# Second cross attention of a fused gated block: head stacks of keys and queries copied through DRAM

## The chip, the cores and the metric

One Trainium2 chip, one core of it. The metric is device time in microseconds of one execution, lower is better; times are medians of several executions, and the profile is one execution recorded by the hardware profiler. TensorE is PE in the profile, VectorE is DVE, ScalarE is ACT, GpSimd is POOL and SyncE, which here only issues DMAs, is SP.

## The reference, cut to what matters

Two layers of a Flamingo-like block for 8 batches of 256 rows of 256 numbers: cross attention, mixture of experts, a second cross attention, a last linear layer. The change lies in the second layer:

```python
# x: (8, 256, 256), ctx: (8, 256, 256); H = 16 heads of DK = 16
xn = layernorm(x)
q, k, v = xn @ Wq + bq, ctx @ Wk + bk, ctx @ Wv + bv     # split into 16 heads
s = einsum('bhqd,bhkd->bhqk', q, k) / sqrt(DK) + rel_bias(rel, 256)
o = softmax(s) @ v
x = x + tanh(g_xattn[1]) * (o @ Wo + bo)
x = x + tanh(g_ffn[1]) * (layernorm(x) @ sign(weight).T)
```

`x` at its start holds the outputs of the experts: each row is a sum of four rows of a DRAM table `scratch_oe`, weighted by the router.

## The kernel before

The program has three phases: first cross attention (to about 440 us), experts (to about 700 us), and `xattn1`, the second cross attention with the last linear layer. Only `xattn1` and small pieces of the tables that it is given are touched.

`xattn1` runs over 8 batches in slots. A slot is the attention of batch b in 16 heads; in between the heads stand pieces for batch b+1 ("ahead": context, projections, head stacks) and batch b-1 ("behind": output projection, last layer). The order is written out by hand in `USES`: name of the piece, ahead or behind, the head after which TensorE makes it, which of three PSUM banks (`ps_work`) it fills, and its lag, which is how many heads later `take` empties the bank. Every engine walks through the same heads in its own fixed order and waits on semaphores; nothing is reordered at run time. Scores, turned probabilities and output sums have two PSUM buffers each.

One head costs TensorE two matmuls for scores (L2189) and four transposes of the probabilities (L2198, the "turn"); every fourth head it does 16 matmuls with the values (L2216). VectorE adds the relative bias and takes the row maximum (L1966, `bias`), ScalarE takes the exponentials (L2059), and one of the two copies the turned probabilities from PSUM (`copy_probs`): VectorE for the heads in `BY_DVE`, ScalarE for the others. TensorE is always two heads ahead with scores: at head 14 of slot b it starts scores(b+1, 0).

The projections q and k come out of TensorE in a (feature, row) layout, 16 features to a head. Scores want each head's features at the start of a 64-partition half, padded with zeros. To get there, TensorE multiplies q and k, each split into a high and a low part, with selection matrices `sel` (L2161): pieces q0 to q3 and k0 to k3, four matmuls each, each evicted by ScalarE (L2048) to `stacked`. The buffers `stacked` are double buffered by batch. `turned2`, `qk2` hold the high and low parts (`hi` by ScalarE, L2034 and L2039; `lo` by VectorE, L1915 and L1922).

VectorE also runs `front` (adds the residual, L1869, statistics, and the normalised rows `xn`, L1885) for batch b+1 at the heads `FRONT_AT`, and `late` (the same for x3, L1904 being `x3n`) for batch b-1 at `LATE_AT`. GpSimd does in every slot: `rstds` for b+1, `combine(b+2)` (multiplies gathered rows by weights, L1807, and adds them, L1809 and L1813), `gather(b+3)` (8 indirect DMAs, L1796), `rstds` for b-1 and `with_bias(b+1)` (L1826). `front` waits for `summed`, the end of combine. SP loads the context and stores the output, one DMA each per slot (L1752, L1756).

Ahead of slot 0 the same pieces are made for batch 0 and, as far as they don't depend on x, for batch 1 (`IN_FIRST`). The last gathered rows of the experts come late there, and x of batch 0 hangs on them.

## Time and profile before

| | us |
|---|---|
| median of 3 runs | 1037.27 (1032.02 to 1037.71) |
| profiled execution, its own time | 1040.8 |
| span of its trace | 1039.1 |
| TensorE matmuls busy | 952.7 (92%) |
| VectorE busy | 644.1 (62%) |
| ScalarE busy | 531.0 (51%) |
| GpSimd busy | 344.7 (33%) |
| mean granted TensorE clock | 0.964 |

Busy shares are averages over three unlike phases. Matmuls are pipelined: one of 0.28 us may start 0.12 us after the one before, so time on TensorE is read from the starts, not from durations. A clock of 1.00 is 2.4 GHz, 0.50 is 1.2 GHz.

### The profile page before, as it was taken

To read this page: it belongs to the slowest core of one execution; us is meant where nothing else is said; L and a number is where in the kernel's file an instruction comes from. 1 tells how busy PE (TensorE), PEld (TensorE's weight loads), DVE (VectorE), ACT (ScalarE), POOL (GpSimd) and SP (SyncE) were. 2 spreads that over 40 slices of the span, in tenths; PEclk is the share of its full clock that TensorE was granted. 3 is DMA by queue.
4 is the path that set the end of the run, shared out by engine and by line. 5 is a ranking of instruction groups with operands and counts; after the bars stand their busy time and mean duration, and the time that the engine had idled before them with its cause. 6 is when DMAs were issued, how large, how long until landed. Compare 5 with 4: busy or idle time off the path is not lost. (4 is left out here: it accounts for less than half of the span.)

```text
span 1039.1 us, 20326 instructions
## 1 busy us (share of the span) xinstructions
PE 952.7 (92%) x6614; PEld 750.5 (72%) x6614; DVE 644.1 (62%) x1826; ACT 531.0 (51%) x1013; POOL 344.7 (33%) x372
## 2 busy tenths in 40 slices
PE   1999999999999999778999999986799999999984
PEld 1876777777777755547999999975567777777763
DVE  4445566766666557674555655564458877787763
ACT  3455354444435332013565655632477678777771
POOL 1000103240404030263444444447845643731000
PEclk9999999999999999997999999998689999999997
DMA  7998011212112020275776667623111101100000
GB/s 248 104 231 306 21 42 37 68 51 53 63 40 83 1 83 1 71 277 167 222 206 207 211 211 221 204 79 102 41 52 42 54 29 50 50 20 10 8 3 21
DMA packets 83485, 103.68 MB, mean 100 GB/s; under 512 B 9808, under 2 KB 70768, under 8 KB 83424
## 3 DMA queue, kind: packets, MB, share of 16 engines
q1 hardware_dynamic: 66016, 76.06, 26.0%
q0 software_dynamic: 6144, 16.34, 4.9%
q10 hardware_dynamic: 11264, 10.49, 2.9%
q8 instruction: 35, 0.57, 0.2%
q14 instruction: 26, 0.21, 0.1%
HBM read 67.55 MB, written 35.76 MB: 99 GB/s over the span
## 5 line engine op out<-in xcount | busy, mean ns | idle before, releaser
L2059 ACT ACTIVATE area<-area,c_max_neg 128x256 f32<-128x256 f32 x256 | 116.4, 508 | 29.8 <-DVE c_max_neg L1966 27.9
L917 ACT ACTIVATE a_probs<-a_scores 128x1024 f32<-128x1024 f32 x64 | 65.5, 1024 | 119.7 <-PE a_pv L1064 98.1
L1966 DVE CUSTOM_DVE_ANT_0 area<-c_scores,rel_bias 128x256 f32<-128x256 f32 x256 | 97.2, 419 | 27.9 <-issue 13.3
L2198 PE MATMUL c_turn<-ident,area 128*128 128x128 f32 x512 | 88.1, 297 | 9.6 <-ACT area L2059 7.2
L726 DVE TENSOR_SCALAR a_probs<-a_probs 128x1024 f32<-128x1024 f32 x64 | 44.3, 692 | 82.2 <-ACT a_probs L917 81.3
L2198 PEld LDWEIGHTS c_turn<-ident,area 128*128 128x128 f32 x512 | 56.5, 146 | 38.3 <-issue 21.1
L1551 PE MATMUL m_h<-m_xeT_hi,m_w_hi 128*128 128x320 f32 x256 | 81.3, 317 | 2.7 <-DVE m_xeT_lo L1410 2.7
L1552 PE MATMUL m_h<-m_xeT_lo,m_w_hi 128*128 128x320 f32 x256 | 80.9, 316 | 0.0
L1553 PE MATMUL m_h<-m_xeT_hi,m_w_lo 128*128 128x320 f32 x256 | 80.7, 315 | 0.0
L1287 POOL TENSOR_TENSOR m_w_lo<-m_w,m_w_hi 128x512 fp32r<-128x512 f32 x32 | 41.3, 1291 | 118.5 <-ACT m_w_hi L1443 117.0
L375 POOL DMA_INDIRECT scratch_xe<-area,r_send_index x64 | 68.8, 1074 | 24.2 <-issue 17.3
L1050 PE MATMUL a_scores<-a_qT,a_kT 64*128 64x256 f32 x512 | 72.8, 402 | 0.3 <-ACT a_probs L917 0.3
L1064 PE MATMUL a_pv<-a_probs,a_v 128*64 128x256 f32 x512 | 69.4, 392 | 0.3 <-ACT a_oT L924 0.3
L2189 PE MATMUL c_scores<-c_kS,c_qS 64*128 64x256 f32 x256 | 66.1, 341 | 1.9 <-DVE c_max_neg L1966 1.0
L654 POOL TENSOR_TENSOR a_var_eps<-a_moments,eps 128x4 f32<-128x4 f32 (+1 forms) x16 | 4.6, 285 | 183.7 <-DVE a_moments L698 168.1
L1796 POOL DMA_INDIRECT area<-scratch_oe,c_index_now x56 | 54.1, 966 | 20.8 <-issue 14.9
L1050 PEld LDWEIGHTS a_scores<-a_qT,a_kT 64*128 64x128 f32 x512 | 45.6, 186 | 18.4 <-issue 12.5
L1349 DVE TENSOR_TENSOR m_w_lo<-m_w,m_w_hi 128x512 fp32r<-128x512 f32 x32 | 22.0, 691 | 58.2 <-ACT m_w_hi L1443 58.2
L1551 PE MATMUL m_out<-m_w_hi,m_e_gated_hi 128*128 128x256 f32 (+1 forms) x192 | 56.9, 296 | 0.6 <-DVE m_e_gated_lo L1414 0.6
L1819 POOL TENSOR_TENSOR c_var_eps<-c_moments,eps 128x2 f32<-128x2 f32 x16 | 3.2, 200 | 159.5 <-DVE c_moments L1899 79.8
L2071 ACT COPY c_pT<-c_turn 128x512 f32<-128x512 f32 x88 | 51.5, 585 | 9.0 <-PE c_turn L2198 8.5
L2189 PEld LDWEIGHTS c_scores<-c_kS,c_qS 64*128 64x128 f32 x256 | 39.3, 193 | 22.0 <-issue 7.5
(308 smaller groups left out, 2721.6 us busy)
## 6 DMA issues: line engine op xcount, KB each, us to landing
m_w<-in_L_ffn_w SPq DMA_DIRECT2D x96, 256.0 KB, 3.7
scratch_xe<-area SPq DMA_DIRECT2D x40, 256.0 KB, 3.4
m_xe<-scratch_xe SPq DMA_DIRECT2D x32, 256.0 KB, 2.6
scratch_oe<-m_oe ACTq DMA_DIRECT2D x32, 256.0 KB, 4.2
scratch_rel<-a_oT SPq DMA_DIRECT2D x1, 4088.0 KB
a_spread_own<-scratch_rinv SPq DMA_DIRECT2D x14, 256.0 KB, 4.0
rel_bias<-scratch_rel SPq DMA_DIRECT2D x1, 3072.0 KB, 14.6
x_all<-in_x SPq DMA_DIRECT2D x8, 256.0 KB, 3.2
```

Source lines behind the costliest of these rows:

```text
L375: self.nc.gpsimd.indirect_dma_start(out=scratch_xe, out_offset=bass.IndirectOffsetOnAxis(ap=self.send_index[p][:, t, k:k + 1], axis=0), in ...
L917: nc.scalar.activation(probs[:, g % 2], ps_scores[:, g % 2], ACT.Exp, scale=SC).then_inc(exp_ready, 1)
L1050: ins = nc.tensor.matmul(ps_scores[:, j % 2, h, t, :], qkT["k"][p][rows, j, t * P:(t + 1) * P], qkT["q"][p][rows, j, :], start=True, stop= ...
L1064: ins = nc.tensor.matmul(pair_o[h * D0:(h + 1) * D0, :], v_heads[b % 2][:, t, 2 * j + h, :], probs[:, j % 2, h, t, :], start=(t == 0), sto ...
L1551: nc.tensor.matmul(out, a[0], b[0], start=first, stop=False)
L1552: nc.tensor.matmul(out, a[0], b[1], start=False, stop=False)
L1553: return nc.tensor.matmul(out, a[1], b[0], start=False, stop=last)
L1796: nc.gpsimd.indirect_dma_start(out=rows[:, t, k, :], out_offset=None, in_=scratch_oe, in_offset=bass.IndirectOffsetOnAxis(ap=index_now[:, ...
L1966: nc.vector.tensor_tensor_reduce(s_neg[:, h % 2, t, :], ps_scores[:, h % 2, t, :], rel_bias[:, h, (1 - t) * P:(1 - t) * P + S], 1.0, 3.0e3 ...
L2059: nc.scalar.activation(probs[:, h % 2, t, :], s_neg[:, h % 2, t, :], ACT.Exp, bias=max_neg[:, h % 2, t:t + 1], scale=-1.0).then_inc(probs_ ...
L2189: ins = nc.tensor.matmul(ps_scores[:, h % 2, t, :], stacked["q"][p][at, m, t * P:(t + 1) * P], stacked["k"][p][at, m, :], start=True, stop ...
L2198: ins = nc.tensor.transpose(ps_turn[:, h % 2, tk, tq * P:(tq + 1) * P], probs[:, h % 2, tq, tk * P:(tk + 1) * P], ident[:])
```

## The change

The keys of all heads, and the queries of heads 8 to 15, are no longer stacked by selection products. ScalarE and VectorE evict q and k as before; then SP stores both parts to a DRAM table `scratch_parts`, waits for that, and reads back per head half and row block with eight DMAs (16 partitions, 1 KB runs) straight into `stacked`. Pieces k0 to k3, q2 and q3 leave `USES`; q0 and q1 stay. q moves from head 8 to 6, and ctx, k, x and q are emptied one head after they are made instead of two. VectorE copies the probabilities of 3 heads instead of 5. GpSimd gathers for b+2 early in the slot and combines at its end, after `x3n`; `LATE_AT` moves a head later. Scores of the next batch wait for `stacks_in` at head 14. The counting of `x2_ready` takes over what `combined` did.

```diff
-    BY_DVE = (1, 4, 7, 10, 13)
+    BY_DVE = (5, 8, 12)
...
-        USES = (("ctx", True, 0, 0, 2), ("oj0", False, 2, 1, 1), ("oj1", False, 3, 2, 1), ("k", True, 3, 0, 2), ("x", True, 4, 1, 2),
-                ("o", False, 5, 2, 1), ("k0", True, 6, 0, 2), ("y", False, 7, 1, 1), ("q", True, 8, 2, 2), ("k1", True, 9, 0, 2),
-                ("v", True, 10, 1, 2), ("q0", True, 11, 2, 2), ("q1", True, 12, 0, 2), ("x3", False, 12, 1, 1), ("k2", True, 13, 2, 2),
-                ("ff", False, 14, 0, 1), ("k3", True, 14, 1, 1), ("q2", True, 15, 2, 2), ("q3", True, 15, 1, 2))
+        USES = (("ctx", True, 0, 0, 1), ("oj0", False, 2, 1, 1), ("oj1", False, 3, 2, 1), ("k", True, 3, 0, 1), ("x", True, 4, 1, 1),
+                ("o", False, 5, 2, 1), ("q", True, 6, 0, 1), ("y", False, 7, 1, 1), ("q0", True, 8, 0, 2), ("v", True, 10, 2, 2),
+                ("q1", True, 11, 0, 2), ("x3", False, 12, 1, 1), ("ff", False, 14, 0, 1))
...
-        LATE_AT = (8, 9, 10)
+        LATE_AT = (9, 10, 11)
...
+            def stack(name, b, p, nth, emptied):
+                sp.wait_ge(bank_free[BANK[name]], emptied)
+                c0 = name == "q"
+                half = slice(P * c0, D)
+                lo = M // 2 * c0
+                n = "qk".index(name)
+                for part in range(2):
+                    sp.dma_start(scratch_parts[n, p, part, half].rearrange("(c r) s -> r c s", r=P), qk2[name][part][:, c0:C].bitcast(F32)).then_inc(parts_saved, 16)
+                sp.wait_ge(parts_saved, 32 * (nth + 1))
+                for h in range(2):
+                    for r in range(4):
+                        rows = scratch_parts[n, p, ORDER[name][r]].rearrange("(m h i) s -> h i m s", h=2, i=DK)[h, :, lo:M]
+                        at = 64 * h + DK * r
+                        sp.dma_start(stacked[name][p][at:at + DK, lo:M, :].bitcast(F32), rows).then_inc(stacks_in, 16)
...
+            def slot(b, p, loads, behind):
+                if loads:
+                    sp.wait_ge(ready["ctx"], b + 2)
+                    load(b + 2)
+                stack("k", b + 1, 1 - p, 2 * b + 2, NB * b + AHEAD - BEHIND + 1 + UPTO.index("k"))
+                stack("q", b + 1, 1 - p, 2 * b + 3, NB * b + AHEAD - BEHIND + 1 + UPTO.index("q"))
+                if behind:
+                    store(b - 1, 1 - p)
...
-            def slot(b, p, more, behind, combines, gathers):
+            def slot(b, p, more, behind, brings):
                 if more:
                     rstds(b + 1, 0)
-                if combines:
-                    combine(b + 2, p)
-                if gathers:
-                    gather(b + 3)
+                if brings:
+                    gather(b + 2)
                 if behind:
                     rstds(b - 1, 1)
                     pool.wait_ge(x3_ready, T * b)
                 if more:
                     with_bias(b + 1, 1 - p)
+                if brings:
+                    if behind:
+                        pool.wait_ge(x3n_ready, T * b)
+                    combine(b + 2, p)
...
+                    if not isinstance(b, int) or b > 1:
+                        act.wait_ge(parts_saved, 64 * b)
+                    elif b == 1:
+                        act.wait_ge(parts_saved, 32 if name == "k" else 96)
...
                             emptied("q0")
-                            emptied("k0")
+                            pe.wait_ge(stacks_in, 256 * (b + 2))
```

## Rows read from the trace of the kernel before

**Rows 1.** The chain that ended last: start us, us, what.
```profile
787.12 0.59 ACT c_oT_hi L2034
...
929.99 0.60 ACT c_oT_hi L2034
```

**Rows 2.** Windows: busy us and instructions by engine, clock, DMA share, GB/s.
```profile
core 0: us, PE busy (x) PEld busy (x) DVE busy (x) ACT busy (x) POOL busy (x), PEclk, DMA share, GB/s
852.00:887.70 35.70, 34.50 (x281) 27.22 (x281) 28.41 (x101) 27.19 (x62) 18.56 (x19) 1.00 0.15 44
```

**Rows 3.** Timeline of VectorE at head 3: start us, us, engine, line, what.
```profile
852.15 2.98 DVE L1885 TENSOR_SCALAR area<-area,c_moments,c_rstd 128x256 f32<-128x256 f32 x2
855.05 0.41 DVE L1966 CUSTOM_DVE_ANT_0 area<-c_scores,rel_bias 128x256 f32<-128x256 f32 x1
```

**Rows 4.** Timeline of GpSimd over the same stretch.
```profile
848.92 3.60 POOL L1807 TENSOR_TENSOR area<-area,c_weight_now 128x2048 f32<-128x2048 f32 x1 [0.16 <-POOL c_weight_now L1804]
852.60 2.38 POOL L1809 TENSOR_TENSOR area<-area 128x1024 f32<-128x1024 f32 x1
855.06 1.28 POOL L1813 TENSOR_TENSOR area<-area 128x512 f32<-128x512 f32 x1
```

**Rows 5.** Timeline of TensorE at selection products, heads 11 to 15.
```profile
871.06 0.36 PE L2161 MATMUL c_work<-c_q_hi,selq_hi 128*128 128x256 f32 x1
...
871.71 0.50 PE L2189 MATMUL c_scores<-c_kS,c_qS 64*128 64x256 f32 x2
872.14 0.66 PE L2198 MATMUL c_turn<-ident,area 128*128 128x128 f32 x4
...
878.02 0.28 PE L2161 MATMUL c_work<-c_k_hi,selk_hi 128*128 128x256 f32 x1
...
878.58 0.50 PE L2189 MATMUL c_scores<-c_kS,c_qS 64*128 64x256 f32 x2
...
879.42 0.37 PE L2161 MATMUL c_work<-c_q_hi,selq_hi 128*128 128x256 f32 x1
...
880.54 0.50 PE L2189 MATMUL c_scores<-c_kS,c_qS 64*128 64x256 f32 x2
```

**Rows 6.** Timeline of ScalarE around head 11.
```profile
871.10 0.91 ACT L2059 ACTIVATE area<-area,c_max_neg 128x256 f32<-128x256 f32 x2 [0.52 <-DVE c_max_neg L1966]
871.91 0.56 ACT L2071 COPY c_pT<-c_turn 128x512 f32<-128x512 f32 x1
872.39 0.91 ACT L2059 ACTIVATE area<-area,c_max_neg 128x256 f32<-128x256 f32 x2
```

**Rows 7.** Timelines of VectorE and GpSimd ahead of the slots.
```profile
716.05 0.84 DVE L2004 TENSOR_SCALAR area<-c_rows_first,row_weight 128x256 f32<-128x256 f32 x2
...
715.57 0.96 POOL L1796 DMA_INDIRECT area<-scratch_oe,c_index_now  x1 [0.30 <-issue]
```

**Rows 8.** Timeline of the queue of SyncE in the first cross attention.
```profile
331.44 2.37 SPq L605 DMA_DIRECT2D a_spread_own<-scratch_rinv  x4
```

**Rows 9.** DMA issues: count, KB each, median us to landing.
```profile
scratch_oe<-m_oe ACTq DMA_DIRECT2D x32, 256.0 KB, 4.2
...
out<-area SPq DMA_DIRECT2D x8, 256.0 KB, 2.2
```

**Rows 10.** Timelines of VectorE and TensorE ahead of slot 0.
```profile
731.93 0.88 DVE L1922 SCALAR_TENSOR_TENSOR c_q_lo<-c_work,b_neg,c_q_hi 128x256 fp32r<-128x256 f32 x2 [3.28 <-ACT c_q_hi L2039]
...
737.47 0.51 PE L2189 MATMUL c_scores<-c_kS,c_qS 64*128 64x256 f32 x4 [0.72 <-ACT c_qS L2048]
```

**Rows 11.** Windows of slot 0, and its first q projection on TensorE.
```profile
742.00:750.00 8.00, 8.00 (x32) 5.57 (x34) 5.35 (x23) 5.53 (x13) 6.78 (x7) 0.50 0.18 51
...
760.00:770.00 10.00, 8.59 (x74) 5.61 (x72) 5.18 (x23) 7.71 (x18) 4.87 (x5) 0.98 0.24 68
...
757.53 0.56 PE L2116 MATMUL c_work<-c_xT_hi,l_wq_hi 128*128 128x256 f32 x1
```

**Rows 12.** Timeline of TensorE: two turns at half clock.
```profile
755.00 1.11 PE L2198 MATMUL c_turn<-ident,area 128*128 128x128 f32 x4
...
756.76 1.11 PE L2198 MATMUL c_turn<-ident,area 128*128 128x128 f32 x4
```

More of the change, by code:

```diff
@@ L51, in flamingo_kernel @@
     scratch_rinv = nc.dram_tensor("scratch_rinv", [2, H0 // 2, S], F32, kind="Internal").ap()
+    scratch_parts = nc.dram_tensor("scratch_parts", [2, 2, 2, D, S], F32, kind="Internal").ap()
     scratch_xe = nc.dram_tensor("scratch_xe", [E * CAP, D], F32, kind="Internal").ap()
@@ L84, in flamingo_kernel @@
         swT = sb("swT", [P, C, D], F32R)
-        sel = {n: [sb(f"sel{n}_{part}", [P, 4, 2, 4, DK], F32R) for part in ("hi", "lo")] for n in ("q", "k")}
+        sel = {n: [sb(f"sel{n}_{part}", [P, 4, 2, 4, DK], F32R) for part in ("hi", "lo")] for n in ("q",)}
         b_cols = sb("b_cols", [P, 2, C])
@@ L1312, in _ @@
             split_w2(E - 1, 1)
-            blocks = {("q", 0): (0, 1), ("q", 1): (2, 3), ("k", 0): (0, 2), ("k", 1): (1, 3)}
+            blocks = {("q", 0): (0, 1), ("q", 1): (2, 3)}
             for n, part in blocks:
                 nc.gpsimd.memset(sel[n][part][:].bitcast(F32), 0.0).then_inc(w2_hi, 1)
-            pool.wait_ge(w2_hi, E + 4)
+            pool.wait_ge(w2_hi, E + 2)
             for (n, part), at in blocks.items():
@@ L1678, in xattn1 @@
         STACKS = [u[0] for u in USES if u[0] not in ready]
+        parts_saved = sem("parts_saved")
+        stacks_in = sem("stacks_in")
+        ORDER = {"q": (0, 0, 1, 1), "k": (0, 1, 0, 1)}
+        scratch_parts = env["scratch_parts"]
         hi_out = {n: sem(f"{n}_hi_out") for n in ("ctx", "k", "o", "x3", "x", "q")}
@@ L1701, in xattn1 @@
         FIRST = [u[0] for u in USES if u[1] and u[0][0] not in "xq"] + [u[0] for u in USES if u[1] and u[0][0] in "xq"]
-        SECOND = [n for n in FIRST if n[0] not in "xq" and n != "k3"]
-        IN_FIRST = [(n, 0) for n in FIRST if n in SECOND or n == "k3"] + [(n, 1) for n in SECOND] + [(n, 0) for n in FIRST if n[0] in "xq"]
+        SECOND = [n for n in FIRST if n[0] not in "xq"]
+        IN_FIRST = [(n, 0) for n in FIRST if n in SECOND] + [(n, 1) for n in SECOND] + [(n, 0) for n in FIRST if n[0] in "xq"]
         FIRST_STACKS = [(n, b) for n, b in IN_FIRST + [(n, 1) for n in STACKS if n not in SECOND] if n in STACKS]
@@ L1756, in store @@
                 sp.dma_start(out_rows[bass.ds(b, 1)].rearrange("b p t d -> p (b t) d"), x3[p][:]).then_inc(stored[p], 16)
-            for b in (1, 2, 3):
-                sp.wait_ge(ready["ctx"], b)
-                load(b)
-            store(0, 0)
-            with sp.Fori(2, B // 2) as i:
-                for p in range(2):
-                    b = 2 * i + p
-                    sp.wait_ge(ready["ctx"], b)
-                    load(b)
-                    store(b - 3, 1 - p)
-            store(B - 3, 1)
+            def stack(name, b, p, nth, emptied):
[12 more added lines that the diff above has]
+                        sp.dma_start(stacked[name][p][at:at + DK, lo:M, :].bitcast(F32), rows).then_inc(stacks_in, 16)
@@ new lines, in _, with first_stack @@
+            UPTO = [u[0] for u in USES if u[3] == BANK["k"]]
+            BEHIND = sum(1 for u in USES if u[3] == BANK["k"] and not u[1])
+            AHEAD, NB = len(UPTO) - BEHIND, len(UPTO)
+            FIRST_UPTO = [nb for nb in IN_FIRST + [(n, 1) for n in FIRST if n not in SECOND] if nb[0] in UPTO]
+            def first_stack(name, b, nth):
+                stack(name, b, b, nth, FIRST_UPTO.index((name, b)) + 1)
+            def slot(b, p, loads, behind):
[6 more added lines that the diff above has]
+                    store(b - 1, 1 - p)
@@ L1769, in _ @@
+            sp.wait_ge(ready["ctx"], 1)
+            load(1)
+            first_stack("k", 0, 0)
+            sp.wait_ge(ready["ctx"], 2)
+            load(2)
+            first_stack("k", 1, 1)
+            first_stack("q", 0, 2)
+            first_stack("q", 1, 3)
+            with sp.Fori(0, B // 2 - 2) as i:
+                slot(2 * i + 1, 1, True, True)
+                slot(2 * i + 2, 0, True, True)
+            slot(B - 3, 1, True, True)
+            slot(B - 2, 0, False, True)
             store(B - 2, 0)
@@ L1847, in _ @@
             combine(1, 1)
-            gather(2)
-            slot(0, 0, True, False, True, True)
+            slot(0, 0, True, False, True)
             with pool.Fori(0, B // 2 - 2) as i:
-                slot(2 * i + 1, 1, True, True, True, True)
-                slot(2 * i + 2, 0, True, True, True, True)
-            slot(B - 3, 1, True, True, True, False)
-            slot(B - 2, 0, True, True, False, False)
-            slot(B - 1, 1, False, True, False, False)
+                slot(2 * i + 1, 1, True, True, True)
+                slot(2 * i + 2, 0, True, True, True)
+            slot(B - 3, 1, True, True, True)
+            slot(B - 2, 0, True, True, False)
+            slot(B - 1, 1, False, True, False)
             rstds(B - 1, 1)
@@ L1872, in front @@
                 if step in (None, 1):
-                    dve.wait_ge(x2_ready, T * (b + 1))
+                    dve.wait_ge(x2_ready, T * K + T * (b + 1))
                     for t in range(T):
@@ L2004, in combine_first @@
                             ins = nc.vector.tensor_scalar(x2[0][:, t, :], rows_first[:, t, k, :], w, None, ALU.mult)
-                        ins.then_inc(combined, 1)
-                dve.wait_ge(combined, T * K)
+                        ins.then_inc(x2_ready, 1)
+                dve.wait_ge(x2_ready, T * K)
                 dve.sem_inc(summed, 1)
@@ L2250, in _ @@
             stacks_ready()
+            pe.wait_ge(stacks_in, 384)
             scores(0, 0, 0)
```

10 lines of the change are left out of this document (4 added, 6 removed).

## Prediction

> **What bounds the kernel now.** I read the granted clock and the busy slices of the page first, then the chain that ended last, the windows of single batches, each engine's timeline over one batch, and the DMA issues by line. The change touches only the third phase, so only the stretch from about 700 us on matters. There the same pattern returns once per batch (I call it a slot: the 16 heads of batch b, with pieces of batches b+1 and b-1 between them). The slot's length is read off one event in the chain, the cast of oT at head 6: 787.12 and, four slots later, 929.99 [rows 1], so 142.87 / 4 = 35.7 us. In such a slot TensorE has work in 34.50 of 35.70 us at full clock, VectorE in 28.41 and ScalarE in 27.19 [rows 2]. TensorE sets the pace nearly everywhere; one place differs. At head 3 VectorE's two `xn` instructions take 2.98 us together and the next bias pass starts only at 855.05 [rows 3]. GpSimd's multiply of the gathered rows (848.92, 3.60 us) ends at 852.5, where the first `xn` instruction can run, and its add (852.60, 2.38 us) ends at 855.0, where the second ends [rows 4]. ScalarE and then TensorE wait for that bias pass.
>
> The Trainium skill says it outright (SBUF — State Buffer, section "SBUF: two separate sides"): GpSimd and a VectorE instruction in a two-port mode hold one pair of ports in turn, and the loser waits the whole instruction. The trace agrees, 2.98 us for two instructions of some 0.37 us.
>
> **The change, part by part.**
>
> *Selection products that go.* Per slot TensorE no longer builds k0 to k3, q2 and q3. A stack after a turn costs 871.06 to 871.71 = 0.65 us [rows 5]; that is k0, k1 and k2. k3 costs 878.02 to 878.58 = 0.56, q2 and q3 together 879.42 to 880.54 = 1.12. Sum 3 x 0.65 + 0.56 + 1.12 = 3.63 us of TensorE per slot. ScalarE loses six evictions and gains two probability copies (VectorE copies 3 of 16 heads instead of 5): a copy is 871.91 to 872.39, 0.48 us [rows 6], an eviction of the same size is put at the same, so minus 4 x 0.48 = 1.9 us. VectorE loses two copies of its own, about 1.2 us.
>
> *GpSimd combines late.* combine(b+2) now waits for x3n at head 11, gather comes ahead of it. The collision at head 3 disappears: 2.98 - 0.74 = 2.2 us per slot. Beside a running gather a VectorE instruction of the same kind takes its normal time: 0.84 us for two with an indirect DMA issue at 715.57 next to it [rows 7]. What is late next: combine takes 3.60 + 2.38 + 1.28 [rows 4] and some waits, 7.6 us after head 11, and `front` wants it on VectorE at head 0 of the next slot, 5 heads (about 9 us) later. That leaves 1 to 1.5 us of slack; if it is gone, VectorE stalls there.
>
> *Slot without DMA limits.* Floor: TensorE alone, 35.7 - 2.2 - 3.63 = 29.9 us. Ceiling: the freed TensorE time turns wholly into waits, 33.5 us. Between them: the freed places are heads 9, 13, 15 and parts of 6, 8 and 14. A bare head costs TensorE the scores (0.43, 871.71 to 872.14) and a turn of 0.41, 0.84 us; ScalarE needs 0.81 for two exponentials and 0.48 for the copy, 1.29 us [rows 6]. So a bare head cannot fall below 1.29, and evictions now come one head after their product, so ScalarE waits for the product, evicts, and only then copies and starts the next exponentials. Walking the 16 heads with these prices, I lose about 1.4 of the 3.63 us: 0.5 at heads 10 and 2 each, where ScalarE's copy of the output sums waits for the values matmuls one head earlier and the exponentials queue behind it, and 0.4 over heads 14 to 0. 29.9 + 1.4 = 31.3 us, nearer to the floor than to the ceiling because two banks of scores and turns let each engine run a head ahead.
>
> *The round trip through DRAM.* Per slot SP issues 4 stores and 16 loads more, one after the other, beside the old load and store. Issue: four DMAs in 2.37 us [rows 8], 0.5 to 0.6 us each. Landing: a 256 KB store of this phase 2.2 us, one of the phase before, beside other traffic, 4.2 us [rows 9]. Neither is a copy into 16 partitions with 1 KB runs, so these are bounds, and I take 3.0 for a store (2.5 after the second is issued) and 3.0 for a load. k is in SBUF as two parts 1.2 us after its product at head 3. SP then: two stores 1.0, landing 2.5 after the last, eight loads 8 x 0.52 = 4.2, so k's loads are issued about 8.9 us after the product. q was emptied at head 7, by about 7.6 us, and waits behind them on SP: two stores 1.0, landing 2.5, eight loads 4.2, landing 3.0, so q lands near 8.9 + 10.7 = 19.6 us. TensorE wants it at head 14, which by the walk comes 19.7 us after k's product. With landings of 2.2 q is there at 17.2 and there is no wait; with 4.2 and issues of 0.6 it is there at 24.8, a wait of 5 us. SP's loads write 1 MB in 4.2 us, near what these queues carry at all, and GpSimd's gathers run in between, so I lean above the middle: a wait of 1.2 us per slot. Slot 32.5 us. Behind a TensorE wait at head 14 stand scores(b+1,0), the values of head 12, turn 14 and ff; VectorE and ScalarE wait one head later.
>
> The Trainium skill speaks against eight loads of 16 partitions each (SBUF — State Buffer, "Door 1: The DMA port swizzle"): 16 neighbouring partitions reach only 4 of 16 ports. As an estimate from its 436 GB/s over 16 ports, 1 MB over the eight even and then the eight odd ones takes about 4.8 us, against my 4.2 of issue; by the page the slot would be 0.6 us longer and the sum 3.6 us more. No row here writes so few partitions.
>
> *Before the slots.* q_lo of batch 0 is done at 731.93 + 0.88 = 732.8 and scores start at 737.47 [rows 10], 4.7 us. Now the q half of heads 8 to 15 must go out and back: 1.0 + 2.5 + 4.2 + 3.0 = 10.7 us. Plus 6.0 us (bounds 4.0 with 2.2 us landings, 8.5 with 4.2 and slow issues). The k stacks saved ahead of that are worth nothing: x waits for the gathered rows, not for them.
>
> *Slot 0.* It begins at half clock: 0.50 granted from 742 to 750, and 0.98 only after the q projection of 12 matmuls that starts at 757.53 [rows 11]; turns stand 1.76 us apart meanwhile [rows 12]. That projection moves from head 8 to 6, so two heads (1.76 against about 1.5) come at full clock, and k3, q2, q3 leave. Sum minus 2.2 us, bounds 0 and minus 5. Slot 7 builds nothing for a next batch; ScalarE copies two heads more, plus 0.3 us.
>
> **Sum**, against the profiled execution (1040.8 us, span 1039.1): six full slots (1 to 6) x (35.7 - 32.5) = minus 19.2; plus 6.0; minus 2.2; plus 0.3. Minus 15.1, so 1025.7 there. The median of the runs is 1037.27, 3.5 us lower; with the same difference, 1022.
>
> **Rivals.**
> 1. *The forecast*, slot 32.5, a small wait at head 14. 1022 us; with slots of 32 to 33.3, 1019 to 1027. Chance 0.50.
> 2. *The transfer is hidden.* Landings of 2.2 to 2.6 us and the walk or better: slots of 30.7 to 31.3, 6 x 1.2 to 1.8 less, 1011 to 1015 us. For it: the in and out DMAs of this phase land in 2.2 us. Against: SP has 20 issues in a row. Chance 0.20.
> 3. *The SP chain becomes the bound.* Issues of 0.6 us and landings of 3.7 to 4.2 make a wait of 3 to 5 us at head 14, slots of 34.3 to 36.3, and 8.5 ahead of the slots: minus 8.4 to plus 3.6, plus 8.5, minus 2.2, plus 0.3, which is 1035 to 1047 us; it ends above the old time from a wait of about 3.3 us on. For it: serial waits, gathers in flight, everything on one queue. A late combine at head 0 would add to the same. Chance 0.15.
> 4. *The clock falls* (the case on the other side). Between ff at head 14 and k at head 3 there would be only scores, turns, values and transposes left, since q2, q3 and k3 are gone. In slot 0 exactly this work kept the clock at 0.50 once an idle stretch had lowered it [rows 11]. If TensorE waits at head 14 long enough (about 1.5 us or more), heads 14 to 2 run at half clock: a bare head goes from 0.84 to 1.76 us [rows 12], and the other work of TensorE in that stretch doubles too, 15 us where the walk has 8.3, plus 6.7 us per slot, 6 x 6.7 = 40: 1062 us; if it happens in half of the slots 1042. Against it: ordinary slots have the same bare heads 0 to 2 at clock 1.00. Chance 0.15.
>
> **Numbers.** Likeliest 1022 us. Rivals 1 to 3 reach from 1011 to 1047; leaving out about 0.05 below and 0.15 above gives 1009 to 1041. Faster by more than 0.5% (below 1032; 0.5% is what a measurement of this kernel can tell from no change) is rival 1, rival 2 and what is left below 1035 of rival 3, 0.50 + 0.20 + 0.05 = 0.75. Within 0.5%: 0.07 of rival 3 and 0.02 of rival 4, 0.09. Slower: 0.03 + 0.13 = 0.16.
>
> **What would show it.** The `xn` instructions at 0.41 us each in every slot, and GpSimd's multiply starting after x3n. The slot, by the cast of oT, at 32.5 (31 to 33.3). First scores about 6 us later after q_lo. No selection products on k. TensorE's idle time ahead of scores at head 14 with a DMA as its releaser: about 1 us; none means rival 2, over 3 us rival 3. Granted clock below 1.00 between 785 and 1000 us means rival 4. What would make the prediction wrong most easily is the time of the two round trips behind each other (8.9 + 10.7 us against the 19.7 that TensorE leaves them), and VectorE waiting for combine at head 0.

## The result and the profile after

The changed kernel takes 1031.98 us (median of 20 runs, 1027.16 to 1038.21), the kernel before 1038.37 us (20 runs beside them). The ratio is 0.994, 95% interval 0.9919 to 0.996: faster, by 6.4 us where I had forecast 15. The profiled execution takes 1031.68 us with a span of 1029.9, against 1040.8 and 1039.1.

The third phase begins with a memset at 700.69 us before and 696.81 after. The changed code lies behind it, and in the traces of all the kernels below this memset starts somewhere between 696.8 and 702.5. A comparison of two single spans therefore carries some 4 us that aren't the change's (9.2 us between the spans, 5.3 within the phase). I go by lengths inside the phase. The phase itself got 5.3 us shorter (338.4 to 333.1): 3.65 us longer up to the first scores, 0.9 shorter from there to oT of slot 1, 8.65 shorter over the next six slots, 0.6 longer at the end.

The slot, by the same cast as in [rows 1], from ScalarE's timeline of the changed kernel (start us, us, engine, line, operation, tiles):

```profile
785.95 0.59 ACT L2078 CAST c_oT_hi<-c_work 128x512 fp32r<-128x512 f32 x1
...
923.60 0.59 ACT L2078 CAST c_oT_hi<-c_work 128x512 fp32r<-128x512 f32 x1
```

137.65 / 4 = 34.4 us, where [rows 1] give 35.7 and I had said 32.5. The four slots aren't equal (34.19, 35.30, 33.83 and 34.33). The window of the third of them, with the columns of [rows 2]:

```profile
855.44:889.27 33.83, 31.38 (x257) 24.38 (x258) 26.52 (x99) 25.59 (x58) 18.38 (x19) 1.00 0.51 116
```

TensorE works 31.38 us in it, 3.1 less than in [rows 2], but it is now idle for 2.45 us of the slot instead of 1.2. More than half of that stands in one place, scores of head 14, in every slot (timeline of TensorE; in brackets the idle time ahead and its releaser):

```profile
803.91 0.49 PE L2238 MATMUL c_scores<-c_kS,c_qS 64*128 64x256 f32 x2 [1.61 <-DMA c_qS<-scratch_parts]
838.73 0.49 PE L2238 MATMUL c_scores<-c_kS,c_qS 64*128 64x256 f32 x2 [2.28 <-DMA c_qS<-scratch_parts]
873.06 0.50 PE L2238 MATMUL c_scores<-c_kS,c_qS 64*128 64x256 f32 x2 [1.31 <-DMA c_qS<-scratch_parts]
906.94 0.50 PE L2238 MATMUL c_scores<-c_kS,c_qS 64*128 64x256 f32 x2 [1.32 <-DMA c_qS<-scratch_parts]
941.48 0.49 PE L2238 MATMUL c_scores<-c_kS,c_qS 64*128 64x256 f32 x2 [1.57 <-DMA c_qS<-scratch_parts]
```

What that wait hangs on is one chain on SP's queue. Its timeline over one slot:

```profile
783.90 0.38 SPq L1771 DMA_DIRECT2D scratch_parts<-c_k_hi  x1
784.33 0.47 SPq L1771 DMA_DIRECT2D scratch_parts<-c_k_lo  x1
787.91 4.95 SPq L1777 DMA_DIRECT2D c_kS<-scratch_parts  x8
792.98 0.35 SPq L1771 DMA_DIRECT2D scratch_parts<-c_q_hi  x1
793.38 0.44 SPq L1771 DMA_DIRECT2D scratch_parts<-c_q_lo  x1
798.43 3.60 SPq L1777 DMA_DIRECT2D c_qS<-scratch_parts  x8
```

q's parts are ready at 790.1 but SP is busy with k's loads until 792.9. Then the q stores take 5.0 us to land, and SP has issued the last of the eight q loads at 802.0. In the next slot, the one with the wait of 2.28 us, a single q load took SP 1.22 us to issue (at 832.82) where most take 0.43; why is open. DMA issues of the window from 780 to 1000 us (count, KB each, median us to landing):

```profile
c_kS<-scratch_parts SPq DMA_DIRECT2D x48, 128.0 KB, 4.7
c_qS<-scratch_parts SPq DMA_DIRECT2D x48, 64.0 KB, 2.1
...
scratch_parts<-c_k_lo SPq DMA_DIRECT2D x6, 256.0 KB, 4.1
...
scratch_parts<-c_q_lo SPq DMA_DIRECT2D x6, 128.0 KB, 5.4
```

VectorE's two `xn` are undisturbed, as the change wants, and `x3n`, the rows that `late` normalises eight heads earlier, is not. Timelines of VectorE and GpSimd:

```profile
796.24 1.71 DVE L1948 TENSOR_SCALAR c_x3n<-area,c_moments,c_rstd 128x256 f32<-128x256 f32 x2
...
813.59 0.89 DVE L1929 TENSOR_SCALAR area<-area,c_moments,c_rstd 128x256 f32<-128x256 f32 x2
...
796.19 1.27 POOL L1868 TENSOR_TENSOR area<-area,bo_g 128x512 f32<-128x512 f32 x1
```

At head 3 the two take 0.89 us where [rows 3] have 2.98. At head 11 GpSimd's bias addition (796.19 to 797.46) now lies on top of `x3n`: the collision has moved.

To see what each place is worth I read where TensorE's turn (four transposes, c_turn) of each head starts and take the distance to the turn of the next head. The table has one slot of each kernel, from head 6 of slot 2 on; the numbers are worked out from the timelines (late_c_moments_s. is late_combine_moments_sooner):

```
from head          6    7    8    9    10   11   12   13   14   15   0    1    2    3    4    5    sum
before             1.70 2.43 3.44 1.65 2.43 1.49 2.94 1.50 2.43 1.96 2.45 1.66 1.85 3.28 2.91 1.74 35.86
after              2.44 2.43 2.49 1.65 2.40 1.47 2.45 3.36 1.96 1.02 2.76 1.83 1.86 3.28 2.45 1.45 35.30
no_round_trip      2.43 2.44 2.49 1.65 2.43 1.47 2.46 1.01 1.96 1.01 2.77 1.83 1.85 3.33 2.45 1.46 33.04
late_combine_only  1.67 2.40 3.43 1.66 2.42 2.71 3.36 1.49 2.43 1.96 2.46 1.65 1.86 3.27 2.46 1.45 36.68
late_c_moments_s.  1.68 2.39 3.44 1.65 2.43 1.49 2.94 1.49 2.43 1.97 2.45 1.65 1.86 3.28 2.45 1.45 35.05
early_combine      2.44 2.43 2.49 1.65 2.40 1.47 2.46 2.96 1.96 1.02 2.77 1.82 1.86 3.32 5.80 1.48 38.33
```

The slot shown is the longest of its kernel wherever the slots differ. The stall of [rows 3] is in the columns of heads 4 and 5: 0.46 + 0.29 = 0.75 us here, 0.57 to 0.62 in the other three slots of the kernel before. I had priced it at 2.2. The reason is what TensorE has to do meanwhile. VectorE stands from 852.15 to 855.05, and TensorE (kernel before) begins the twelve matmuls of the k product at 852.42, goes on to scores and a turn, and is at the next transposes at 855.19:

```profile
852.42 0.36 PE L2116 MATMUL c_work<-c_ctxT_hi,l_wk_hi 128*128 128x256 f32 x1
...
855.19 0.66 PE L2123 MATMUL c_work<-ident,area 128*128 128x128 f32 x4
```

### The profile page after: what moved, and what is told of

Its sections match the earlier page's. It is cut to its first block and busy times, and to the rows that moved or that the text cites. A ratio compares the mean times of both kernels' runs of the same rounds, so it can differ in the third digit from the quotient of the medians.

```text
span 1029.9 us, 19976 instructions
## 1 busy us (share of the span) xinstructions
PE 926.9 (90%) x6422; PEld 724.5 (70%) x6422; DVE 631.3 (61%) x1810; ACT 516.0 (50%) x981; POOL 341.8 (33%) x366
## 5 line engine op out<-in xcount | busy, mean ns | idle before, releaser
L2247 PE MATMUL c_turn<-ident,area 128*128 128x128 f32 x512 | 88.8, 299 | 11.6 <-ACT area L2108 10.8
L2247 PEld LDWEIGHTS c_turn<-ident,area 128*128 128x128 f32 x512 | 57.2, 147 | 40.4 <-issue 21.2
L2120 ACT COPY c_pT<-c_turn 128x512 f32<-128x512 f32 x104 | 60.9, 585 | 20.9 <-PE c_turn L2247 20.9
L1551 PE MATMUL m_out<-m_w_lo,m_e_gated_hi 128*128 128x256 f32 (+1 forms) x192 | 53.8, 280 | 0.0
```

The costliest lines, as they stand in the source:

```text
L1551: nc.tensor.matmul(out, a[0], b[1], start=False, stop=False)
L2120: nc.scalar.copy(pT[:, h % SLOTS], ps_turn[:, h % 2]).then_inc(pT_act, 1)
L2247: ins = nc.tensor.transpose(ps_turn[:, h % 2, tk, tq * P:(tq + 1) * P], probs[:, h % 2, tq, tk * P:(tk + 1) * P], ident[:])
```

## The experiments

Each kernel ran beside the kernel before on the same chip. The kernel before took 1038.37 us beside the changed kernel and 1038.99, 1039.50 and 1037.93 us beside the three groups of the others, so ratios are the safer comparison between kernels. "Slot" is the mean of four distances in one traced execution, between the cast of oT in slots 1 and 5; "wait" is TensorE's idle time ahead of scores at head 14 with a DMA as its releaser, 0 where there is none in a slot.

| kernel | median us (runs) | ratio to before, 95% interval | slot us | wait us |
|---|---|---|---|---|
| before | 1038.37 (20) | | 35.7 | none |
| after | 1031.98 (20) | 0.994 (0.9919 to 0.996) | 34.4 | 1.3 to 2.3 |
| late_combine_only | 1044.41 (6) | 1.0047 (1.0026 to 1.0069) | 36.7 | none |
| no_round_trip | 1021.96 (4) | 0.9836 (0.9806 to 0.9866) | 32.7 | none |
| q_stores_first | 1027.12 (4) | 0.9881 (0.9852 to 0.9909) | 33.7 | 0 to 1.8 |
| k_only | 1026.24 (4) | 0.9881 (0.9854 to 0.9908) | 34.0 | none |
| k_only_spread | 1022.76 (4) | 0.9822 (0.9774 to 0.987) | 33.2 | none |
| late_combine_bias_sooner | 1038.59 (10) | 0.9995 (0.9969 to 1.0021) | 35.8 | none |
| early_combine | 1048.57 (5) | 1.009 (1.0056 to 1.0124) | 37.5 | 0.5 to 1.9 |
| bias_sooner | 1030.78 (10) | 0.9916 (0.9883 to 0.995) | 34.3 | 0 to 1.8 |
| late_combine_moments_sooner | 1033.27 (9) | 0.9944 (0.9924 to 0.9965) | 35.1 | none |
| spread_bias_sooner | 1020.78 (4) | 0.9826 (0.9796 to 0.9857) | 33.2 | none |

### What the late combine is worth alone: late_combine_only

The kernel before with GpSimd's new order and nothing else of the change.

```diff
-        LATE_AT = (8, 9, 10)
+        LATE_AT = (9, 10, 11)
...
-                if combines:
-                    combine(b + 2, p)
-                if gathers:
-                    gather(b + 3)
+                if brings:
+                    gather(b + 2)
...
+                if brings:
+                    if behind:
+                        pool.wait_ge(x3n_ready, T * b)
+                    combine(b + 2, p)
```

> The kernel before with GpSimd's new order alone: gather early, combine after x3n, late one head later; selection products, lags and probability copies as before. Theory A (the collision at head 3 is on the path): slots shorten by about 2.2 us, 35.7 to 33.5, six of them, so 12 to 13 us faster, near 1025. Theory B (TensorE sets the pace, the wait only moves, or a new collision at x3n takes it back): less than 4 us faster. If A, most of what the whole change gives comes from this part, and the transfers give nothing or less.

It is slower than before, with slots of 36.7: neither 33.5 nor a small gain. The stall at head 3 is gone (columns 4 and 5 of the table), but `x3n` takes the blow. Timelines of VectorE, GpSimd and TensorE:

```profile
834.52 1.71 DVE L1906 TENSOR_SCALAR c_x3n<-area,c_moments,c_rstd 128x256 f32<-128x256 f32 x2 [0.45 <-POOL c_rstd L1821]
...
834.48 1.28 POOL L1826 TENSOR_TENSOR area<-area,bo_g 128x512 f32<-128x512 f32 x1
...
836.89 0.66 PE L2200 MATMUL c_turn<-ident,area 128*128 128x128 f32 x4 [1.15 <-DVE c_pT L1975]
```

VectorE's copy of the probabilities stands behind `x3n`, and TensorE's turn waits 1.15 us for it: columns 11 and 12 are 1.22 and 0.42 us longer. The stall that cost TensorE 0.75 us was traded for one that costs 1.64. My forecast's price fell here. The new collision at `x3n` that theory B named is there, but it takes back more than the old one had cost.

### What the transfers cost: no_round_trip

This kernel leaves the stores and loads out of the slots, and the waits for them. From batch 2 on it works with the keys and queries of earlier batches; it is a measurement of time alone.

```diff
-                stack("k", b + 1, 1 - p, 2 * b + 2, NB * b + AHEAD - BEHIND + 1 + UPTO.index("k"))
-                stack("q", b + 1, 1 - p, 2 * b + 3, NB * b + AHEAD - BEHIND + 1 + UPTO.index("q"))
...
-                            pe.wait_ge(stacks_in, 256 * (b + 2))
+                            if isinstance(b, int) and b == 0:
+                                pe.wait_ge(stacks_in, 512)
```

> The changed kernel with the stores and loads of the stacks left out of the slots: they are done for batches 0 and 1 ahead of slot 0 and never again, so batches 2 to 7 use stale keys and stale queries of heads 8 to 15. Theory A (the wait at head 14 for the DMA chain is what holds the slot at 34.3 us): slots fall to 31.3 to 32, some 15 us less than the changed kernel, near 1016. Theory B (the engines' own coupling after evictions moved one head up sets 34 us): slots stay above 33.5, time within 4 us of the changed kernel.

Slots of 32.7 us and 10 us off the time of the changed kernel, between the two theories. The table shows where the slots differ from those of the changed kernel: in the column of head 13 alone, 3.36 against 1.01 (2.40 to 2.69 against 1.01 in the other slots). So the transfers cost one wait and no other place of the slot, on average 34.4 - 32.7 = 1.7 us. And without any transfer the slot of the new order is 32.7, not my 31.3: no speed of the queue could have reached the 32.5 that I forecast with a wait in it.

### What in the chain is late: q_stores_first and k_only

The first issues the q stores ahead of k's loads, with a semaphore for each. `stack` is split for it into `save` (the stores) and `bring` (the loads). To have the semaphore, GpSimd's wait for its copied weights moves to the one that it uses for the rest of combine.

```diff
-                stack("k", b + 1, 1 - p, 2 * b + 2, NB * b + AHEAD - BEHIND + 1 + UPTO.index("k"))
-                stack("q", b + 1, 1 - p, 2 * b + 3, NB * b + AHEAD - BEHIND + 1 + UPTO.index("q"))
+                save("k", b + 1, 1 - p, NB * b + AHEAD - BEHIND + 1 + UPTO.index("k"))
+                save("q", b + 1, 1 - p, NB * b + AHEAD - BEHIND + 1 + UPTO.index("q"))
+                bring("k", b + 1, 1 - p)
+                bring("q", b + 1, 1 - p)
```

> The changed kernel with SP's order altered: both stores of q stand ahead of the eight loads of k, each with its own semaphore. In the changed kernel the q stores take 5.1 us to land behind the k loads against 1.7 to 1.9 with idle queues. Theory A (q's stores queue behind k's loads): they land in 2 us, the wait at head 14 (1.3 to 2.3 us) falls below 0.5, slots 33 us, 6 to 9 us less than the changed kernel. Theory B (issue and landing of 16 loads in a row is the bound, the order is indifferent): within 2 us of the changed kernel.

DMA issues of this kernel in the same window:

```profile
c_qS<-scratch_parts SPq DMA_DIRECT2D x48, 64.0 KB, 5.5
...
scratch_parts<-c_q_lo SPq DMA_DIRECT2D x6, 128.0 KB, 1.8
```

The same store lands in 1.8 us instead of 5.4 once no loads of k are queued ahead of it, and now the q loads land in 5.5 instead of 2.1. The Trainium skill (DMA: Bandwidth & Descriptors, "Queues, rings and completion order") has a rule that fits: a transfer's completion is written only after every earlier write of the same DMA engine. The traces agree with it, since whatever is issued next after the 1 MB of k pays some 3.4 to 3.6 us, though they can't tell a completion held back from data that queue. Paid once and with a store less in the series, the wait is shorter (0.9 to 1.8 us; in two slots no DMA is named, and the distance from head 13 is 0.2 and 0.8 above the bare 1.01) and the slot 33.7, 0.7 less than in the changed kernel. Theory A was right on the landing, and half right on the slot: the delay went over to the q loads.

In slot 5 of this execution, whose distance to the next slot is not in the mean, the clock fell behind a wait of 1.73 us, and turn 14 and the last layer's matmuls behind it ran slower (distance from head 14 of 3.46 us where the table has 1.96):

```profile
937.66 1.12 PE L2252 MATMUL c_turn<-ident,area 128*128 128x128 f32 x4
```

The second sends only k through DRAM, in the slots and ahead of them; q2 and q3 are selection products again, both at head 15.

```diff
+                ("q2", True, 15, 2, 2), ("q3", True, 15, 1, 2))
...
-                stack("q", b + 1, 1 - p, 2 * b + 3, NB * b + AHEAD - BEHIND + 1 + UPTO.index("q"))
```

> The changed kernel with q2 and q3 made by selection products again at head 15, so that only keys go through DRAM. TensorE has 1.12 us more per slot, ScalarE two evictions more, SP ten DMAs fewer. Theory A (the second round trip is the bound): no TensorE wait for DMA at head 14, slots about 32.5 to 33, and about 3 us less ahead of slot 0, so 8 to 12 us less than the changed kernel. Theory B (one round trip or the engines hold it): within 3 us.

No wait at head 14, as theory A said, but slots of 34.0 where it had 32.5 to 33. The distance from head 15 is 1.96 us where no_round_trip has 1.01, and that from head 1 is 0.34 to 0.48 longer; on the average of four slots the two products cost 33.95 - 32.72 = 1.2 us. The queries' round trip spares these 1.2 and takes 1.7 in waiting, and spread out the products will cost less still: it is a part of the change that loses. On k's round trip TensorE doesn't wait. The slots account for some 3 of the 5.7 us by which this kernel is faster than the changed one. Another 1.7 lie ahead of them, where the first scores come 38.7 us after the start of the phase and not 40.4.

### Where products are free: k_only_spread

Against k_only:

```diff
-                ("o", False, 5, 2, 1), ("q", True, 6, 0, 1), ("y", False, 7, 1, 1), ("q0", True, 8, 0, 2), ("v", True, 10, 2, 2),
-                ("q1", True, 11, 0, 2), ("x3", False, 12, 1, 1), ("ff", False, 14, 0, 1),
-                ("q2", True, 15, 2, 2), ("q3", True, 15, 1, 2))
+                ("o", False, 5, 2, 1), ("q", True, 6, 0, 1), ("y", False, 7, 1, 1), ("q0", True, 8, 0, 2), ("q1", True, 9, 1, 2),
+                ("v", True, 10, 2, 2), ("q2", True, 11, 0, 2), ("x3", False, 12, 1, 1), ("q3", True, 13, 2, 2), ("ff", False, 14, 0, 1))
```

> This kernel sends only the keys through DRAM, as the k-only run did, and moves the four selection products of the queries back to separate heads: q0 at head 8, q1 at head 9, q2 at head 11, q3 at head 13. In the k-only run TensorE's turn of head 9 lasted 1.96 us and that of head 15 2.17 us, and head 8 had none at 1.01. Theory A (a selection product costs TensorE what its turn grows by over a bare head of 1.01 us, and heads 9 and 10 hold a hole that one product fills at no cost): the slot goes from 33.95 us to about 33.2, so the time falls by about 5 us from the 1026.2 of the k-only run, to 1021. Rival B (the place of a product doesn't matter, since TensorE is the bound all through the slot and the same columns run): within 2 us of the k-only run, 1024 to 1028.

Slots of 33.2, as expected, and 3.5 us off the time of k_only where I had said 5; 9 us under the changed kernel (ratios to the kernel before 0.9822 and 0.994). A product at head 9 costs nothing: the distance from head 9 is 1.65 us with it and 1.65 in the changed kernel without it, since without it the next turn waits there 0.57 us for ScalarE. The one at head 13 costs 1.49 - 1.01 = 0.48. Place counted, and rival B fell. Its slot by the cast of oT:

```profile
785.06 0.59 ACT L2075 CAST c_oT_hi<-c_work 128x512 fp32r<-128x512 f32 x1
...
917.97 0.59 ACT L2075 CAST c_oT_hi<-c_work 128x512 fp32r<-128x512 f32 x1
```

### What the late combine is worth in the changed kernel: early_combine

The changed kernel with GpSimd's old order and LATE_AT (8, 9, 10), the reverse of the first diff.

> The changed kernel, with the combine of GpSimd back at its old place in the slot (after the early reciprocal deviations) and the late deviations back at heads 8 to 10; keys and queries still go through DRAM. What the late combine gives inside the changed kernel is the difference to it. Theory A (TensorE is idle only for the 0.74 us of the VectorE stall, net of the collision at head 11 that the late order brings): between 0 and 1 us a slot, 0 to 6 us in all, so 1032 to 1038. Rival B (my forecast's pricing, 2.2 us a slot): 1045 or more. Rival C (the k product now lies elsewhere and no longer hides any of the stall, so that all 2.6 us of the delay of xn reach TensorE and push the k store and the DMA wait behind it): 2.6 us a slot or more, 1048 or more.

Slots of 37.5, 1048.57 us. Without the late combine the rest of the change makes the kernel slower, by 0.9%. VectorE and GpSimd at head 3, and TensorE behind them:

```profile
818.25 5.24 DVE L1927 TENSOR_SCALAR area<-area,c_moments,c_rstd 128x256 f32<-128x256 f32 x2
...
817.31 3.60 POOL L1849 TENSOR_TENSOR area<-area,c_weight_now 128x2048 f32<-128x2048 f32 x1 [0.16 <-POOL c_weight_now L1846]
820.99 2.34 POOL L1851 TENSOR_TENSOR area<-area 128x1024 f32<-128x1024 f32 x1
...
823.54 0.66 PE L2170 MATMUL c_work<-ident,area 128*128 128x128 f32 x4 [1.63 <-DVE area L1927]
```

The mechanism is that of [rows 3, 4]: the first tile ends when the multiply ends (820.91), the second when the add ends (823.33). But `xn` now meets the multiply 0.94 us after its start and not 3.2, so it takes 5.24 us where it took 2.98, and TensorE runs out of work.

Rival C held in size, about 3.1 us a slot, but not in its reason. The k product covers the stall here as it did in the kernel before:

```profile
819.24 0.36 PE L2163 MATMUL c_work<-c_ctxT_hi,l_wk_hi 128*128 128x256 f32 x1
```

It is the stall that is longer. In the kernel before, two things stand between the moments and `xn` on VectorE, which put `xn` off until the multiply had nearly ended:

```profile
849.64 0.69 DVE L1915 TENSOR_TENSOR c_ctxT_lo<-c_work,c_ctxT_hi 128x512 fp32r<-128x512 f32 x1 [1.17 <-ACT c_ctxT_hi L2034]
850.24 0.68 DVE L1973 COPY c_pT<-c_turn 128x512 f32<-128x512 f32 x1
```

The change empties ctx a head sooner, and it gives that copy to ScalarE (`BY_DVE`). So VectorE comes to `xn` 2.3 us sooner and stands 2.3 us longer. No kernel has these two pieces alone, so this reading of the timelines wasn't tested by itself.

Part of the 3.1 us is the clock. It was granted at 0.83 from 820 to 830 us, after the idle stretch (a turn then takes 1.12 us): of the 3.35 us that the table has more for head 4, 1.63 are the wait. The other slots of this execution have such a stretch too, at 0.83 to 0.87.

So the late combine and the rest of the change aren't terms of a sum. "As changed" is everything else together: stacks through DRAM, ctx, k, x and q emptied a head sooner, q at head 6, three copies on VectorE. These weren't run apart.

| slot us (time us) | combine early | combine late |
|---|---|---|
| the rest as before | 35.7 (1038.4) | 36.7 (1044.4) |
| the rest as changed | 37.5 (1048.6) | 34.4 (1032.0) |

### Where the stall's price goes: late_combine_bias_sooner and late_combine_moments_sooner

Both start from late_combine_only. The first puts the bias addition ahead of the late reciprocal deviations:

```diff
                 if behind:
-                    rstds(b - 1, 1)
                     pool.wait_ge(x3_ready, T * b)
                 if more:
                     with_bias(b + 1, 1 - p)
+                if behind:
+                    rstds(b - 1, 1)
```

> The kernel before with the late combine, and the bias addition of GpSimd put ahead of the late reciprocal deviations, so that it ends before VectorE comes to x3n. In the late-combine-only run the two-tensor work of GpSimd met VectorE's x3n at head 11 (1.71 us for one tile where 0.41 is the undisturbed price), and TensorE's turns of heads 11 and 12 were 1.2 and 0.4 us longer than before the change. Theory A (that collision is all that the late combine lost, and the collision with xn that it removes is worth only the 0.45 and 0.29 us that the turns of heads 4 and 5 were shorter by): the slot goes from 36.7 us to about 35.0, and the kernel takes about 1034, 0.4% less than the kernel before. Rival B (my forecast's pricing, the xn stall is worth 2.2 us a slot once nothing takes it back): slots of 33.5 and a time of about 1024. Rival C (the bias addition then meets another VectorE operation of heads 9 to 11 and stalls that one): slots of 36 or more and a time of 1040 or more.

None of the three was right. The collision is gone, yet the slot is 35.8, as before the change. VectorE's timeline:

```profile
797.32 0.74 DVE L1907 TENSOR_SCALAR c_x3n<-area,c_moments,c_rstd 128x256 f32<-128x256 f32 x2 [0.45 <-POOL c_rstd L1821]
```

`x3n` takes 0.74 us but waits 0.45 for the deviation, and the distances from heads 11 and 12 are 1.74 and 3.36 where before has 1.49 and 2.94: 0.67 us given back. LATE_AT had moved it there. The second kernel moves it back:

```diff
-        LATE_AT = (9, 10, 11)
+        LATE_AT = (8, 9, 10)
```

> The kernel before with the late combine and the bias addition ahead of the late reciprocal deviations, as in the run before last of this idea, but the late moments and x3n stay at heads 8 to 10, as before the change, and not at 9 to 11. That run had slots of 35.76 us, as the kernel before: its turns of heads 4 and 5 were 0.46 and 0.28 us shorter, but the turn of head 10 waited 0.18 us for VectorE's copy of the probabilities, and its gap and the next one were 0.25 and 0.42 us longer, behind an x3n for which VectorE had waited 0.45 us on the reciprocal deviation (c_rstd). Theory A (that x3n, late by a head, gave back what the missing stall brought): the 0.67 us go too, slots of 35.0 to 35.1 us, and the time is about 4 us under the kernel before, 1034 to 1036 against 1039. Rival B (what the stall costs TensorE comes back elsewhere whatever the order, since TensorE has no hole left): slots of 35.7 and a time within 1.5 us of the kernel before.

Slots of 35.05, as said, and 4.7 us less than the kernel before beside it: theory A. A new order on GpSimd and not one transfer more give 0.9944, as much as the whole change:

```profile
779.80 0.58 ACT L2037 CAST c_oT_hi<-c_work 128x512 fp32r<-128x512 f32 x1 [1.13 <-PE c_work L2126]
...
920.01 0.58 ACT L2037 CAST c_oT_hi<-c_work 128x512 fp32r<-128x512 f32 x1 [1.12 <-PE c_work L2126]
```

It also settles the stall's price in the kernel before: 35.72 - 35.05, 0.7 us on TensorE for 2.2 us on VectorE.

### The collision at head 11 in the changed kernel: bias_sooner and spread_bias_sooner

The same five lines on the changed kernel, and on k_only_spread.

> The changed kernel with only the bias addition of GpSimd put ahead of the late reciprocal deviations, so that it no longer meets VectorE's x3n at head 11 (1.71 us there in the changed kernel's trace, 0.41 undisturbed). Theory A (at head 11 the changed kernel's TensorE is not held by x3n, since its turns of heads 11 and 12 are as without the collision, 2.45 and about 1.5 us, and what bounds the slot's end is the wait for the stacked queries): no change, within 3 us of the changed kernel's 1032. Rival B (the delay of x3n is passed on to TensorE at head 12 or later, 0.7 to 1.7 us a slot): 4 to 10 us faster, 1022 to 1028.

No change that can be told from none: 1030.78 against 1031.98, with ratios whose intervals overlap (0.9883 to 0.995 and 0.9919 to 0.996), and slots of 34.3 against 34.4. But they aren't all alike: 33.1, 37.4, 33.3 and 33.4. In the second the clock fell. TensorE waits 1.84 us for the queries at 839.03, and a turn behind it takes 1.11 us, as in [rows 12] (windows of this kernel, then its TensorE):

```profile
830.00:840.00 10.00, 7.95 (x65) 6.18 (x66) 5.87 (x22) 7.87 (x18) 8.34 (x6) 1.00 0.38 93
840.00:850.00 10.00, 9.42 (x53) 6.57 (x53) 6.33 (x26) 6.03 (x13) 1.06 (x3) 0.66 0.18 53
850.00:860.00 10.00, 10.00 (x86) 8.34 (x85) 7.24 (x27) 7.17 (x17) 7.68 (x8) 1.00 0.45 134
```

```profile
839.03 0.49 PE L2239 MATMUL c_scores<-c_kS,c_qS 64*128 64x256 f32 x2 [1.84 <-DMA c_qS<-scratch_parts]
...
841.95 1.11 PE L2248 MATMUL c_turn<-ident,area 128*128 128x128 f32 x4
```

That is my rival 4, in one slot: 4.1 us more than its neighbours, of which the distances from heads 14, 15 and 0 (2.50, 1.77 and 4.14 where the table has 1.96, 1.02 and 2.76) make 2.7, not the 6.7 that I had put. Some 1.2 us of that wait come from one q load that took SP 1.61 us to issue where most take 0.43. The other slots are a microsecond shorter than the changed kernel's, because the wait at head 14 is shorter (0.5 us or less). Transfers landed sooner here (k's loads in 4.4 us, the q stores in 4.7 and 4.8); whether the bias addition has a part in that is open.

> Keys through DRAM, the four query products at heads 8, 9, 11 and 13 (the fastest kernel so far, 1022.8 us with slots of 33.2), and GpSimd's bias addition ahead of the late reciprocal deviations. Theory A (the collision with x3n at head 11 isn't on TensorE's path here, where the turns of heads 10 to 13 are those of the kernel without any DMA wait): no change, within 2 us of 1022.8. Rival B (x3n's extra microsecond is part of the 33.2): up to 0.9 us a slot, 1018 to 1020.

1020.78 us and slots of 33.2: no change against k_only_spread, as theory A said, and the lowest median of all, 0.9826 of the kernel before (k_only_spread 0.9822). The collision at head 11 costs these kernels nothing, though the same collision cost 1.64 us in late_combine_only. The timelines show a difference, which no run tests by itself. In late_combine_only VectorE's own copy of the probabilities of head 10 stands right behind `x3n`, and TensorE waits for it. In the changed kernel ScalarE makes that copy, and what follows `x3n` on VectorE is a bias pass that has time to spare: with the collision gone (bias_sooner), VectorE is done with `x3n` sooner and then waits 0.96 us for ScalarE.

```profile
798.08 0.74 DVE L1949 TENSOR_SCALAR c_x3n<-area,c_moments,c_rstd 128x256 f32<-128x256 f32 x2
799.78 0.43 DVE L2011 CUSTOM_DVE_ANT_0 area<-c_scores,rel_bias 128x256 f32<-128x256 f32 x1 [0.96 <-ACT area L2109]
```

## Why the forecast was too low

The forecast was too low a time: the direction was right, and so were the chain, the place of the new wait and, in their sum, what the products bring. I had minus 15.1 us and the third phase got 5.3 shorter. In slots 1 to 6 I had minus 19.2 and 8.65 came, 10.5 too little; the other terms together made 0.7 good.

1. **The stall at head 3: the step that failed.** "The collision at head 3 disappears: 2.98 - 0.74 = 2.2 us per slot" is VectorE's loss. I then took it off TensorE's slot, "35.7 - 2.2 - 3.63 = 29.9", as if TensorE waited through all of it. TensorE lost 0.6 to 0.75 (table; 0.7 by late_combine_moments_sooner), because the k product runs while VectorE stands. That is 1.5 us a slot, 9 of the 10.5 us. [rows 2] could have told me: TensorE is idle for 1.20 us in the whole slot, so no stall in it can be worth 2.2. A floor of 29.9 under 34.50 - 3.63 = 30.87 us of work contradicts itself. The collision didn't disappear either: it moved to `x3n`, a place that my walk didn't look at. In the changed kernel that cost nothing (bias_sooner), in late_combine_only 1.64 us.
2. **The products.** minus 3.63 + 1.4 = minus 2.2 a slot forecast; no_round_trip gives 35.7 - 32.7 - 0.75 = 2.25. Right, though by another walk: the bare heads 13 and 15 take 1.01 us, below the 1.29 that I had called their bound, the product at head 9 had filled a hole and saves nothing, and heads 0 and 1 give 0.49 back in this slot. They do so in every second slot of the changed kernel, no_round_trip and k_only_spread, those that cross the end of a pass of the loop, whose body holds two slots; that this is the cause wasn't tested.
3. **The round trip.** Wait 1.2 forecast, 1.7 measured (34.4 - 32.7). The total was nearly right by terms that cancel. Counted from the end of the k product, k's loads are issued after 10.2 to 10.9 us (8.9 forecast): its parts are ready after 1.9 and not 1.2, and its stores land in 2.8 and 4.1 (medians), not 2.5. The q half takes 10.8 to 11.6 us more (10.7 forecast). Its stores take 5.0 to 5.8 us to land where I took 2.5, but the loads are issued at 0.43 each and land in 2.1, where I had 0.52 and 3.0. TensorE wants q after 20.3, not 19.7.
4. **Before the slots.** Plus 6.0 forecast, 3.65 measured: ahead of the slots, with no loads of k in front of them, the q stores landed in 1.8 us and the loads in some 2, which is my lower bound (4.0).
5. **Slot 0.** Minus 2.2 forecast, minus 0.9 measured. The clock was granted at 0.86 from 750 to 760 us and at 0.66 from 760 to 770, so it fell a second time after it had risen; the early rise that I counted on came in some of the other kernels (1.00 from 760 on in k_only_spread) and not here.
6. **The rivals.** Rival 2 (hidden) is out: without any transfer the slot is 32.7, not 30.7 to 31.3. Rival 3 has the measured slot in its band (34.3 to 36.3) with a wait half as long as it asked for, so that is luck. The measured time lies between the bands of rivals 1 and 3. Rival 4 did not happen in slots 1 to 6 of the changed kernel's traced execution (clock 1.00 from 780 to 990; it falls to 0.93 from 990 to 1000, in the last slot, which waits for no DMA). But it stands ready: it happened in bias_sooner and in q_stores_first behind the same wait. My "about 1.5 us or more" is no threshold that the runs show, since waits of 1.57 to 2.28 us left the clock at 1.00. Only one of the 20 executions was traced. The two slowest had a mean clock of 0.947 and 0.953, the three fastest 0.960 to 0.961, so how often the clock falls behind the wait is not known.
7. **VectorE waiting for combine at head 0**, which I had called a likely way to be wrong, did not happen. Combine ended at 839.92 in slot 2 of the changed kernel and VectorE came to `front` at 843.33, 3.4 us of slack where I had 1 to 1.5.

What the change is: q through DRAM loses against products at heads 9, 11 and 13 (34.4 against 33.2). The late combine, which looked like a second gain beside the transfers, is a loss by itself (36.7), and the rest of the change is a loss without it (37.5). That k through DRAM gains is argued from the shorter distances in the table (heads 12 to 15), with what came along with it; no run sends only k through DRAM and changes nothing else.

## What to carry to other kernels

A stall on an engine that doesn't set the pace is worth at most the idle time that the pacing engine shows next to it; take that from its own distances from head to head, and check that the sum doesn't fall below the work that is left. But the price belongs to the schedule: move what stands before the collision, and the two engines meet at another moment, the stall gets longer (5.24 us for 2.98) and what it costs goes from 0.7 us to 3.1. So a change in two parts wants its two-by-two table. A transfer issued behind a large one in the same queue pays for the large one; order the short and urgent one first and see what stands behind the large one then, or keep it on the engine if there is a hole for it.

## What was not expected of the hardware

- A 128 KB store took 1.8 us to land ahead of eight 128 KB loads and 5.0 to 5.8 us behind them, on one queue (4.5 to 5.2 in bias_sooner, 6.7 to 7.7 in early_combine). One issue in some of the series of eight takes SP 1.2 to 1.6 us instead of 0.43.
- VectorE's two-tile `xn` took 0.89 us with no GpSimd instruction on top of it, and 2.98 or 5.24 us with the same multiply and add beside it, the tiles ending as they end; only the moment of the meeting differs.
- A wait of 1.84 us on TensorE was followed by a granted clock of 0.66 over the next 10 us (bias_sooner), one of 1.73 us by turns at 1.12 us (q_stores_first), and one of 1.63 us by 0.83 (early_combine), while waits of 1.3 to 2.3 us at the same place left it at 1.00 in slots 1 to 5 of the changed kernel's traced execution. What decides between them is open.
